# The first slot batch of a fused two-block kernel is prepared one linear-attention step sooner, and the attention's gate rows are multiplied in its first batch

## The edit

In the attention, the multiply that makes `wo_b` is issued in window 0 in place of window 1. In the linear attention's last steps, the slots' batch 0 is modulated at the end of step 2 (in place, without the buffer `h0`), its sum, norms and tokens are made within step 3, its tokens are transposed inside `tensor_states` of step 3, and its logits by slot stand ahead of the last `tensor_read`. The first matmul group of `tensor_states` is a function of its own, `tensor_shift`, at the same place. Slot window 1 transposes its tokens behind the sums of slots of batch 0. The amount of arithmetic is the same.

```diff
--- before.py
+++ after.py
@@ -308,7 +308,7 @@
                     if nxt2:
                         norm_pool_rstd(nc, pool, s, "n", TB, T, N, b + 2)
                         low(b + 2, par)
-                    if b == 1:
+                    if b == 0:
                         pool.wait_ge(loads["wo"], 16)
                         pool.wait_ge(loads["gates0"], 16)
                         nc.gpsimd.tensor_tensor(T["wo_b"][:, :, :], T["wo_b"][:, :, :], T["wo"][:, :].unsqueeze(1).to_broadcast([P, B, D]),
@@ -1330,10 +1330,11 @@
                 norm_pool_rstd(nc, pool, s, "n", NT, T, N, q + 2)
             elif q + 2 == STEPS:
                 L.slots.pool_rstd(pool)
+            if q + 1 == STEPS:
+                L.slots.pool_norms(pool, 0)
             pool_queries(pool, q - 1)
-        L.slots.pool_norms(pool, 0)
+        L.slots.pool_next_rstd(pool)
         pool_kernel(pool, STEPS - 1)
-        L.slots.pool_next_rstd(pool)
         pool_queries(pool, STEPS - 1)
 
 
@@ -1427,6 +1428,9 @@
             if q >= 2:
                 vector_output(dve, q - 2)
             vector_kernel(dve, q - 1)
+            if q + 1 == STEPS:
+                L.slots.vector_sums(dve, 0)
+            vector_scaled(dve, q)
             if q + 2 <= STEPS:
                 dve.wait_ge(s["n_h0"], NT * (q + 1))
             if q + 2 < STEPS:
@@ -1434,26 +1438,23 @@
             elif q + 2 == STEPS:
                 L.slots.vector_stats(dve, 0)
             else:
-                dve.wait_ge(s["ht_ps"], STEPS)
-                L.slots.vector_modulated(dve, 0)
+                L.slots.vector_norms(dve, 0)
+                L.slots.vector_tokens(dve, 0)
                 L.slots.vector_stats(dve, 1)
-            vector_scaled(dve, q)
+            vector_query_sums(dve, q - 1)
+            vector_shifted(dve, q)
             if q + 2 < STEPS:
                 vector_offsets(dve, q + 2)
-            if q + 1 == STEPS:
-                L.slots.vector_sums(dve, 0)
-            vector_query_sums(dve, q - 1)
-            vector_shifted(dve, q)
+            elif q + 2 == STEPS:
+                L.slots.vector_modulated(dve, 0)
+        L.slots.vector_low(dve, 0)
         vector_kernel_norm(dve, STEPS - 1)
-        L.slots.vector_norms(dve, 0)
-        L.slots.vector_tokens(dve, 0)
+        L.slots.vector_modulated(dve, 1)
         vector_kernel(dve, STEPS - 1)
-        L.slots.vector_low(dve, 0)
         vector_output(dve, STEPS - 2)
-        L.slots.vector_modulated(dve, 1)
         L.slots.vector_token_maxima(dve, 0)
+        L.slots.vector_slot_maxima(dve, 0)
         vector_query_sums(dve, STEPS - 1)
-        L.slots.vector_slot_maxima(dve, 0)
         vector_output(dve, STEPS - 1)
 
 
@@ -1499,11 +1500,11 @@
         for q in range(1, STEPS):
             if q + 1 < STEPS:
                 scalar_apply(act, q + 1)
+            else:
+                L.slots.scalar_squares(act, 0)
             scalar_keys(act, q)
             if q + 1 < STEPS:
                 scalar_front(act, q + 1)
-            else:
-                L.slots.scalar_squares(act, 0)
             scalar_queries(act, q)
         L.slots.scalar_high(act, 0)
 
@@ -1547,12 +1548,14 @@
                                     start=False, stop=False, skip_group_check=True)
         last.then_inc(s["ka"], 1)
 
-    def tensor_states(pe, q):
+    def tensor_shift(pe, q):
         pe.wait_ge(s["ar"], q + 1)
         for t in range(NT):
             b = SB * q + t // TB
             last = nc.tensor.matmul(ka_ps[:, t, D:2 * D], pick[:, b, :], bias[:, 2, :], start=False, stop=True, skip_group_check=True)
         last.then_inc(s["bln"], 1)
+
+    def tensor_states(pe, q):
         pe.wait_ge(s["rk2"], q + 1)
         pe.wait_ge(s["k4"], q + 1)
         need(pe, s["kw"], SB * q)
@@ -1562,6 +1565,8 @@
             for t in range(TB):
                 nc.tensor.matmul(kv_ps[:, SB * D + k:SB * D + k + 1], k4[:, TB * k + t, :], rk2[:, TB * k + t:TB * k + t + 1],
                                  start=(t == 0), stop=(t == TB - 1))
+        if q + 1 == STEPS:
+            L.slots.tensor_tokens(pe, 0)
         for k in range(SB):
             for t in range(TB):
                 last = nc.tensor.matmul(kv_ps[:, k * D:(k + 1) * D], k2[:, TB * k + t, :], ar[:, TB * k + t, :],
@@ -1582,6 +1587,7 @@
 
     def tensor(pe):
         tensor_transposed(pe, 1)
+        tensor_shift(pe, 0)
         tensor_states(pe, 0)
         for q in range(1, STEPS):
             tensor_queries(pe, q)
@@ -1589,12 +1595,12 @@
             tensor_read(pe, q - 1)
             if q + 1 < STEPS:
                 tensor_transposed(pe, q + 1)
+            tensor_shift(pe, q)
             tensor_states(pe, q)
-        L.slots.tensor_tokens(pe, 0)
         L.slots.tensor_token_logits(pe, 0, 0)
         L.slots.tensor_token_logits(pe, 0, 1)
+        L.slots.tensor_slot_logits(pe, 0)
         tensor_read(pe, STEPS - 1)
-        L.slots.tensor_slot_logits(pe, 0)
 
     L.sync, L.pool_weights, L.pool = sync, pool_weights, pool
     L.vector_weights, L.vector_stats, L.vector_apply, L.vector_scaled, L.vector = vector_weights, vector_stats, vector_apply, vector_scaled, vector
@@ -1713,10 +1719,10 @@
             dve.wait_ge(s["n_rstd"], b)
             dve.wait_ge(s["hsq"], b)
         for t, x in enumerate(tiles(b)):
-            nc.vector.scalar_tensor_tensor(h0[:, t, :], x, N["mv"][:, t, 0:1], row("scr", b), ALU.subtract, ALU.mult).then_inc(s["h1"], 1)
+            nc.vector.scalar_tensor_tensor(ht[:, t, :], x, N["mv"][:, t, 0:1], row("scr", b), ALU.subtract, ALU.mult).then_inc(s["h1"], 1)
         dve.wait_ge(s["h1"], TB * (b + 1))
         for t in range(TB):
-            nc.vector.scalar_tensor_tensor(ht[:, t, :], h0[:, t, :], N["rstd"][:, t:t + 1], row("shr", b), ALU.mult, ALU.add).then_inc(s["ht"], 1)
+            nc.vector.scalar_tensor_tensor(ht[:, t, :], ht[:, t, :], N["rstd"][:, t:t + 1], row("shr", b), ALU.mult, ALU.add).then_inc(s["ht"], 1)
 
     def vector_sums(dve, b):
         dve.wait_ge(s["hsq"], b + 1)
@@ -1887,7 +1893,7 @@
                         last = nc.tensor.matmul(mb[:, k * P:(k + 1) * P], hid[:, j, k * P:(k + 1) * P], T["w2"][:, j, :],
                                                 start=(j == 0), stop=(j == HC - 1))
                 last.then_inc(s["pr_ps"], 1)
-            if fresh:
+            if fresh and tail:
                 tensor_tokens(pe, b, par)
             if back:
                 pe.wait_ge(s["disp"], b)
@@ -1900,6 +1906,8 @@
                         last = nc.tensor.matmul(slot_out(k, D + 1), disp[:, t, k * P:(k + 1) * P], xns[1 - par][:, t, :],
                                                 start=(t == 0), stop=(t == TB - 1), skip_group_check=True)
                 last.then_inc(s["sl_ps"], 1)
+            if fresh and not tail:
+                tensor_tokens(pe, b, par)
             if tail:
                 pe.wait_ge(s["comb"], b - 1)
                 pe.wait_ge(s["proc"], b - 1)
```

## What the kernel has to compute

```python
x = x + ga * softmax_attention(layernorm(x) * (1 + ca) + sa)      # L0, output weights W_out
x = x + gb * experts(layernorm(x) * (1 + cb) + sb)
# L1, linear attention: h is normed and modulated x, q2 and k2 are squared and normalised
kv = einsum('bnc,bnd->bcd', k2, v)
x = x + ga * ((v + einsum('bnc,bcd->bnd', q2, kv) / sqrt(N)) @ Wln + bln)
# L1, slots: h is normed and modulated x again
xn = rms_norm(h, gamma_x); se = rms_norm(slot_embeds, gamma_slot)   # 512 slots
logits = einsum('bsd,etd->bset', xn, se)
dispatch = softmax(logits, axis=1)            # over the 256 tokens
combine = softmax(logits over all 512 slots)
slots = einsum('bsd,bset->betd', xn, dispatch)
x = x + gb * (combine @ (gelu(slots @ w1) @ w2))
```

## The kernel as it stood

| what | value |
|---|---|
| median of 3 runs | 551.53 us (550.55 to 554.21) |
| profiled execution, its own time | 554.41 us |
| span of the profiled execution | 552.6 us |
| TensorE (PE) matmul busy | 491.7 us, 89% |
| VectorE (DVE) busy | 402.0 us, 73% |
| ScalarE (ACT) busy | 307.9 us, 56% |
| GpSimd (POOL) busy | 168.3 us, 30% |

### One profiled run, no edit

One profiled execution on the slowest core, in us unless ns is written; L12 is line 12 of the kernel. 1 busy time (PEld: TensorE's weight loads), 2 busy tenths in 40 slices (PEclk: granted clock), 3 DMA queues, 4 the chain that ended last, 5 costly groups with the idle time before them and its releaser, 6 DMA issues. The chain is left out here.

```text
span 552.6 us, 8772 instructions
## 1 busy us (share of the span) xinstructions
PE 491.7 (89%) x2965; PEld 387.5 (70%) x2965; DVE 402.0 (73%) x1061; ACT 307.9 (56%) x511; POOL 168.3 (30%) x182
## 2 busy tenths in 40 slices
PE   4598899999998699988999999999886999999984
PEld 4465666666665467767777778877775888888873
DVE  6878688888877596887787786667865777777621
ACT  2587577777676446555655655456412566655530
POOL 5311222222121544454456465653121011111000
PEclk9999799999999699999999999999957999999989
DMA  3532023122310020000000000000000000000020
GB/s 103 160 103 96 30 73 96 54 78 74 119 51 2 25 77 1 0 1 2 0 1 1 1 1 1 2 0 1 1 1 0 1 2 0 0 1 2 1 68 9
DMA packets 14509, 17.10 MB, mean 31 GB/s; under 512 B 2506, under 2 KB 12420, under 8 KB 14468
## 3 DMA queue, kind: packets, MB, share of 16 engines
q1 hardware_dynamic: 14084, 16.26, 9.4%
q10 hardware_dynamic: 384, 0.33, 0.2%
HBM read 9.22 MB, written 1.07 MB: 19 GB/s over the span
## 5 line engine op out<-in xcount | busy, mean ns | idle before, releaser
L944 POOL TENSOR_TENSOR aw_lo<-aw,aw_hi 128x512 fp32r<-128x512 f32 x68 | 88.9, 1314 | 69.8 <-ACT aw_hi L1110 69.6
L500 DVE TENSOR_REDUCE a_mx<-a_ring 128x2 f32<-128x512 f32 x128 | 85.3, 685 | 24.6 <-PE a_ring L711 24.0
L591 ACT ACTIVATE a_pt<-a_st 128x512 f32<-128x512 f32 x128 | 74.1, 596 | 32.6 <-PE a_st L737 31.0
L1028 DVE TENSOR_TENSOR su<-sg,t_c 128x512 f32<-128x512 f32 x68 | 46.5, 684 | 32.4 <-PE t_c L1178 17.8
L711 PE MATMUL a_ring<-a_kblk,a_qs 96*128 96x512 f32 x128 | 64.0, 506 | 5.7 <-DMA a_kblk<-a_qk_lo 2.6
L1105 ACT ACTIVATE sg<-t_b 128x512 f32<-128x512 f32 x68 | 40.4, 594 | 48.0 <-PE t_b L1178 47.1
L1110 ACT ACTIVATE aw_hi<-aw 128x512 fp32r<-128x512 f32 x68 | 42.5, 627 | 30.1 <-DVE aw L1037 29.3
L737 PE MATMUL a_st<-a_qs,a_kblk 128*128 128x256 f32 x256 | 55.0, 299 | 4.6 <-ACT a_qs L583 2.4
L737 PEld LDWEIGHTS a_st<-a_qs,a_kblk 128*128 128x128 f32 x256 | 47.4, 196 | 16.2 <-ACT a_pt L591 7.3
L1037 DVE TENSOR_TENSOR aw<-su,t_a 128x512 f32<-128x512 f32 x64 | 43.9, 688 | 6.1 <-POOL aw_lo L944 0.5
L711 PEld LDWEIGHTS a_ring<-a_kblk,a_qs 96*128 96x128 f32 x128 | 26.0, 205 | 26.8 <-DVE a_mx L500 15.2
(11 more groups left out here) (294 smaller groups left out, 1169.7 us busy)
## 6 DMA issues: line engine op xcount, KB each, us to landing
a_qs<-a_qk_hi SPq DMA_DIRECT2D x16, 128.0 KB
a_kblk<-a_qk_hi SPq DMA_DIRECT2D x60, 32.0 KB
a_raw<-in_gu_dram SPq DMA_DIRECT2D x2, 576.0 KB, 3.8
a_qs<-a_qk_lo SPq DMA_DIRECT2D x8, 128.0 KB
a_wmod<-in_gu_dram SPq DMA_DIRECT2D x2, 512.0 KB, 3.6
a_kblk<-a_qk_lo SPq DMA_DIRECT2D x30, 32.0 KB
out_dram<-x SPq DMA_DIRECT2D x1, 896.0 KB, 5.7
x<-in_L_attn_q_dram SPq DMA_DIRECT2D x1, 768.0 KB, 4.5
```

The costliest lines, as they stand in the source:

```text
L500: nc.vector.tensor_reduce(mx[:, qt, g, 2 * ip:2 * ip + 2], ring[k % 2][:, :, :], AX.X, ALU.max).then_inc(s["max"], 1)
L591: nc.scalar.activation(pt[:, g % 2, nt, 2 * ip:2 * ip + 2, :], st[k % 2][:, :, :], ACT.Exp, scale=ATTN_SCALE).then_inc(s["pt"], 1)
L944: nc.gpsimd.tensor_tensor(aw_lo[:, n % HL, :], aw[:, n % AW, :], aw_hi[:, n % HL, :].bitcast(F32), ALU.subtract).then_inc(s["aw_lo"], 1)
L1028: nc.vector.tensor_tensor(su[:, n % SU, :], sg[:, n % 2, :], u_ps[n % 2][:, :], ALU.mult).then_inc(s["su"], 1)
```

## Measured

Run time went down by 1.5%.

| kernel | median | all its runs | span of the profiled execution |
|---|---|---|---|
| before | 552.12 us (4 runs) | 550.55 to 554.21 us | 552.6 us |
| after | 544.47 us (4 runs) | 543.62 to 545.55 us | 543.7 us |

The ratio of after to before is 0.9848, with a 95% interval of 0.9816 to 0.988: 1.5% faster, 7.65 us by the medians. The range given held the time. Both profiled executions are slower than the medians, the one before more so (554.41 us, above all four timed runs, and 545.55 us), so gaps between the two traces add up to 8.86 us.

A forecast was written before the change was run, and what follows sets the result against it. TensorE was taken to bound the attention, and the order of dependent work the end of the linear attention. About 3 us there and 5 us here sum to 8 us, predicting 543.5 us, range 539.5 to 548.5 us.

The forecast's parts named there:

- The stall at the end of window 1: Attention, end of window 1: TensorE's 3.41 us idle plus 1.5 us for half speed, 4.9 us, goes with the earlier multiply.
- The price in window 0: Attention, window 0: the multiply's 2.1 us lock falls on VectorE's maxima, TensorE waits for most, leaving about 3 us.
- The handover: End of the linear attention: earlier transposed tokens and slot logits first save 5 us up to the slot sums.
- I count 5 us saved up to the slot sums; every later slot window starts as much sooner: From linear attention to slots: 5 us saved up to the slot sums carries through to every later slot window.
- Its own chain through VectorE and GpSimd then becomes the limit: Last read-out of the linear attention: with slot maxima beside it, its query norms and output set the pace; no separate size.

## Afterwards

### Why the prediction was right, and where its terms were off

The change made the kernel 1.5% faster (552.12 to 544.47 us, ratio 0.9848, 0.9816 to 0.988). The main cause is a wait of TensorE that is gone in the attention: with the multiply of the gate rows in the first window and nothing else changed, the kernel took 548.77 us against 552.89 us, ratio 0.9914. The second is the new handover at the end of the linear attention, with the first slot batch prepared a step sooner and its logits ahead of the last read-out: with the handover alone it took 549.52 us, ratio 0.9938.

**The stall at the end of window 1 (forecast 4.9 us): right.** TensorE had idled 3.41 us until GpSimd's multiply ended, and then had run at a granted clock of 0.50, which is 1.2 GHz. The stretch with it is 5.05 us shorter now: 3.41 us of wait and 1.64 us of the rest. The forecast took 1.5 us for a half-clock stretch of about 4 us; the trace has over 6 us of it (56.66 to about 63 us). This part of the cost is not fixed: in the run with the multiply and its wait put back into window 1, the wait was 3.41 us again, but the clock fell later and rose sooner, and the same stretch was only 3.89 us longer than without the wait, so 0.48 us beside the wait itself. That the wait itself was the cost was shown by moving only the wait to the first use, with the multiply where it was: 548.2 us, ratio 0.9918, the same 4.3 us sooner in the trace of the attention, and the clock at 1.00 in the stretch after the former wait. The Trainium skill, "TensorE: Matmul & The Clock Gate", section "Part 1: The HAM clock gate", says that "the default state is throttled, and activity releases the throttle"; the trace agrees, with the clock at 0.50 in the 3 us that followed the 3.41 us of idleness and at 1.00 in the same stretch where TensorE idled 0.52 us.

**The price in window 0 (forecast: VectorE held up 2.1 us, and TensorE waiting for most of it, leaving about 3 us): the hold-up right, the wait wrong.** Beside the multiply a 128x16 instruction of VectorE took 2.37 us, in place of 0.36 us for the same one before (0.18 us while GpSimd is idle). But TensorE idled only 0.73 us and came out 0.68 us later, since in the timeline it had a group of 16 matmuls (1.07 us) and further score work ahead of the instruction that needed VectorE's result. So the attention gained 4.37 us and not 3 between the two traces, and 3.46 us against the trace with the multiply and its wait put back (75.76 and 72.30 us at the same mark). The Trainium skill, "SBUF — State Buffer", section "SBUF: two separate sides", describes the port pair that VectorE and GpSimd share as an exclusive lock, held for a whole instruction. The trace agrees: the two instructions end within 0.04 us of each other (39.87 and 39.83 us).

**The handover (forecast 5 us): right in direction, too large.** It gave 3.80 us between the traces and about 3.4 us by its own ratio (0.0062 of 552.89 us; the interval is 2.4 to 4.4 us). The slot sums start 11.80 us sooner, 5.23 us of it brought along from before the handover, which leaves 6.57 us: the first token logits come 3.62 us sooner after the key sums (14.06 us in place of 17.68 us), and from them to the slot sums another 2.95 us are saved. That the order on TensorE matters is shown: with the slot logits put back behind the read-out, and the tokens left early, the kernel took 548.93 us (ratio 0.9921), and VectorE, whose own order stayed the new one, stood idle 4.90 us for them in the trace. How much the early tokens would give under the old order on both engines stays open.

The step that was off was "I count 5 us saved up to the slot sums; every later slot window starts as much sooner". Up to the slot sums even more was saved, but between their start and the next token maxima 9.55 us pass now, and 6.78 us passed before, so 2.77 us are given back there. In both traces these maxima start just as VectorE is done with an instruction (`aw_hi`) at the end of the first batch's own chain: slot sums, reciprocal, scaling, transposes. Three links of it became longer. The reciprocal comes 4.99 us after the sums' start and not 3.27 us, 1.72 us more: the sums took 3.78 us and not 3.23 us, all of it at half clock, and VectorE's order has the low part of the second batch's tokens ahead of it, whose transposes now stand behind the sums. From the reciprocal to TensorE's transposes it is 2.23 us and not 1.58 us, behind logits at half clock. The transposes then took 0.40 us longer.

**"Its own chain through VectorE and GpSimd then becomes the limit": right.** The read-out ends at 405.05 us, VectorE takes its sums at 406.23 us behind the two maxima, and 5.08 us lie between the read-out's end and that of the output. TensorE waits there: the slot sums start 1.77 us after its last work, when that output is done. With the second batch's tokens transposed ahead of the sums, the sums had to wait for these tokens and started 2.67 us later, but the chain behind them was 2.59 us shorter, and the kernel took 544.94 us, no different (ratio 0.9838, 0.9784 to 0.9892).

The sum of these terms was 8 us, the measured difference 7.65 us. That it came so close is in part luck: by the traces two terms were off in opposite ways, the attention with 1.4 us more than forecast, the handover with 1.2 us less.

### What to carry to other kernels

Put a wait right ahead of the first use of what it guards, on the engine that sets the pace: a wait 11 steps ahead of the first use, in windows of 16 steps, cost 3.9 to 5.05 us for a multiply of 2.34 us, and moving the wait alone gave as much as moving the multiply. When an instruction of GpSimd must run beside VectorE, place it where the pacing engine has work queued that needs neither. At a handover between stages, follow the chain to what the next window truly waits for: slot sums that start 6.57 us sooner after the key sums were worth 3.80 us, and with them 2.67 us later the next maxima came at the same time.

### What the runs showed that was not expected

The clock in the handover is not set by the order of the work there alone. Two kernels with the same old order, whose attention reached the same mark within 0.01 us (72.33 and 72.34 us), took 39.91 us for the handover (385.96 to 425.87 us, the multiply alone moved) and 36.96 us (384.15 to 421.11 us, the wait alone moved). The first trace is of the slowest of its five runs (551.41 us), the second of the fastest of its five (546.63 us). Their busy times and granted clock, from 20 us after the start of the handover, first with the multiply moved and then with the wait moved:

```profile
405.96:407.96 2.00, 2.00 (x10) 2.00 (x11) 1.15 (x1) 1.45 (x2) 0.00 (x0) 0.50 0.00 0
407.96:409.96 2.00, 2.00 (x12) 2.00 (x11) 0.58 (x4) 0.00 (x0) 0.00 (x0) 0.50 0.00 0
```

```profile
404.15:406.15 2.00, 2.00 (x19) 2.00 (x19) 1.31 (x5) 1.23 (x1) 0.00 (x0) 1.00 0.00 0
406.15:408.15 2.00, 0.92 (x8) 0.71 (x6) 1.54 (x4) 0.00 (x0) 1.01 (x1) 1.00 0.00 0
```

In the first this stretch ran at half clock, in the second at full clock, and with the same instructions in the same order the handover took 2.95 us longer in the first. Even its start differed (385.96 and 384.15 us), with a half-clock stretch in the linear steps of the first. The new order took 35.91 and 35.92 us in the traces of the kernel after and of the handover alone, so by traces its gain is anything from 1.05 to 4.00 us. This is why the timed ratios decide, with about 3.4 us. How much of that comes through the clock also stays open: in the kernel after the slot logits and the read-out ran at full clock (400 to 405 us), in the kernel before at half clock until 414 us. What moves the moment at which the clock falls, between two executions of nearly the same work, stays open.
